# A transformer block on one core: unread products ahead of the set-up, group 0's rotation swapped between engines, its stack on two queues, steps reordered, x loaded later

## The diff under test

Eight products of two constant tiles, whose result nothing reads, run on TensorE as soon as the mask is made, and four more ahead of the first `lat`. In batch 0, group 0, GpSimd multiplies by the cosine, and VectorE, after its shuffle, multiplies by the sine and adds. Six of that group's twelve stack DMAs are issued by ScalarE and six by SyncE. A few steps of the first batch get slots of their own (only their order matters): VectorE takes `sestat` ahead of the first `shuffle` and `qlo` of groups 1 and 2 earlier, TensorE takes `wqk` of group 2 ahead of `seT`, ScalarE takes `senorm` behind `qhi` of group 1. In each batch SyncE issues the load of x behind one stack more, and GpSimd adds the bias to x later (slot 42.5 instead of 35.25).

```diff
@@ -29,23 +29,35 @@
 MAX_UNITS = ((0, 0, 4), (1, 0, 4), (2, 0, 2), (2, 2, 2), (3, 0, 2), (3, 2, 2))
 EXP_UNITS = ((0, 0, 2), (0, 2, 2), (1, 0, 2), (1, 2, 2), (2, 0, 4), (3, 0, 4))
 EXP_LAST = (1, 3, 4, 5)
+STACK = tuple((n, h) for n in range(TERMS) for h in range(GH))
+STACK_SHARES = (STACK[0::2], STACK[1::2])
+SHARED_STACKS = 1
+ROPE_TURNED = (("sin", 0, 0),)
+EARLY_FILLERS = 8
+FILLERS = {("lat", 0, 0): 4}
 PV_WITH = (1, 1, 3, 3)
 UNIT_SLOTS = GROUP_SLOTS / len(MAX_UNITS)
 
 
-PE_AT = {"lat": -20.25, "wqk": -9.25, "max": 0.0, "neg": 11.0, "exp": 13.25, "v": 14.55, "pv": 15.75, "yT": 28.75, "yTT": 53.5, "cproj": 58.5, "wv": -12.2, "seT": 6}
-ACT_AT = {"xth": -30.5, "lat": -22.0, "khi": -12.85, "qhi": -9.6, "neg": 9.57, "exp": 11.74, "y": 22.25, "yTT": 52.85, "apply": 76.25, "wlat": -30, "senorm": -2, "seT": 7, "seh": 7.1}
-DVE_AT = {"xtl": -32.0, "blat": -28.9, "kvrows": -28.8, "slotg": -28.75, "shuffle": -21.3, "cos": -17.25, "qlo": -10.0, "max": -3.11, "negmax": 6.05, "v": 11.5, "yT": 26.15, "cproj": 55.1, "ln": 56.75, "wlat": -29, "wv": -17.0, "sestat": -17.1, "sescale": -9.2, "sel": 8.5}
-POOL_AT = {"sin": -26.06, "add": -23.69, "klo": -21.92, "mask": 2.69, "bias": 35.25}
-SP_AT = {"xt": -52.5, "x": 23.5, "stack": -22.15, "store": 83.25}
-
-
-def order(at, front=(), last=(), join=()):
+PE_AT = {"lat": -20.25, "wqk": -9.25, "max": 0.0, "neg": 11.0, "exp": 13.25, "v": 14.55, "pv": 15.75, "yT": 28.75, "yTT": 53.5, "cproj": 58.5, "wv": -10.384, "seT": 5.624}
+ACT_AT = {"stack": -9.0, "xth": -30.5, "lat": -22.0, "khi": -12.85, "qhi": -9.6, "neg": 9.57, "exp": 11.74, "y": 22.25, "yTT": 52.85, "apply": 76.25, "wlat": -30.402, "senorm": -2.024, "seT": 7, "seh": 9.429}
+DVE_AT = {"xtl": -32.0, "blat": -28.9, "kvrows": -28.8, "slotg": -28.781, "shuffle": -21.3, "cos": -17.25, "qlo": -10.0, "max": -3.11, "negmax": 6.05, "v": 11.5, "yT": 26.15, "cproj": 55.1, "ln": 56.75, "wlat": -30.314, "wv": -17.071, "sestat": -23.24, "sescale": -7.5, "sel": 9.985}
+POOL_AT = {"sin": -26.06, "add": -23.69, "klo": -21.92, "mask": 2.69, "bias": 42.5}
+SP_AT = {"xt": -52.5, "x": 28.5, "stack": -22.15, "store": 83.25}
+
+PE_EARLY = {("lat", 0, 1): -11.099, ("lat", 0, 2): -6.473, ("lat", 0, 3): 2.93, ("wqk", 0, 0): -9.817, ("wqk", 0, 1): -5.784, ("wqk", 0, 2): 5.42, ("v", 0): 14.309}
+ACT_EARLY = {("lat", 0, 1): -17.39, ("lat", 0, 2): -6.025, ("lat", 0, 3): 2.059, ("khi", 0, 0): -14.377, ("khi", 0, 1): -5.841, ("khi", 0, 2): 5.453, ("qhi", 0, 0): -13.3, ("qhi", 0, 1): -4.402, ("qhi", 0, 2): 4.692, ("xth", 1): 1.5, ("stack", 0, 0): -6.105}
+DVE_EARLY = {("shuffle", 0, 0): -18.709, ("shuffle", 0, 1): -12.839, ("shuffle", 0, 2): -6.098, ("cos", 0, 0): -18.483, ("cos", 0, 1): -8.794, ("cos", 0, 2): 0.11, ("qlo", 0, 0): -11.852, ("qlo", 0, 1): -3.193, ("qlo", 0, 2): 3.507, ("xtl", 1): 0.126, ("v", 0): 11.369}
+POOL_EARLY = {("sin", 0, 0): -27.356, ("sin", 0, 1): -14.142, ("sin", 0, 2): -12.276, ("add", 0, 0): -20.727, ("add", 0, 1): -14.137, ("add", 0, 2): -5.746, ("klo", 0, 0): -20.699, ("klo", 0, 1): -12.957, ("klo", 0, 2): -2.743}
+SP_EARLY = {("stack", 0, 0): -23.836, ("stack", 0, 1): -10.032, ("stack", 0, 2): -1.655}
+
+
+def order(at, front=(), last=(), join=(), early={}):
 
     todo = []
 
     def add(slot, step):
-        todo.append((slot + at[step[0]], len(todo), step))
+        todo.append((early.get(step, slot + at[step[0]]), len(todo), step))
 
     for b in range(B):
         for name in at:
@@ -148,7 +160,7 @@
     f32, f32r, bf16, i32 = mybir.dt.float32, mybir.dt.float32r, mybir.dt.bfloat16, mybir.dt.int32
     ALU, ACT, AX = mybir.AluOpType, mybir.ActivationFunctionType, mybir.AxisListType
 
-    pe_steps = order(PE_AT, PE_FRONT, PE_LAST, PE_JOIN)
+    pe_steps = order(PE_AT, PE_FRONT, PE_LAST, PE_JOIN, PE_EARLY)
     slot_of, turn_of, FILLS = fills(pe_steps)
     misc_no = {s: n for n, s in enumerate(s for s in pe_steps if s[0] in MISC_STEPS)}
 
@@ -391,6 +403,12 @@
         read = ("exp", B - 1, g, len(EXP_UNITS) - 1)
         engine.wait_ge(pair_filled[slot(read)], fill_count(read))
 
+    def stack_rows(engine, g, n, h):
+
+        rows = slice(h * L, (h + 1) * L)
+        parts = (slice(1, 3), slice(0, 4, 2), slice(1, 4, 2))[n]
+        engine.dma_start(fp(qks[n * L:(n + 1) * L, g, :, h, :]), fp(stg[g % 2][rows, parts, :])).then_inc(stacked[g], 16)
+
     def group(b, g, done=1):
         return b * G + g + done
 
@@ -407,7 +425,7 @@
     FIRST_SPLITS = (1, 2, 3, 0)
     GBD_DVE, LOW_DVE, BLAT_DVE, ROWS_DVE, STAT_DVE, WV_DVE = 1, 5, 9, 11, 15, 16
     SE_DVE = WV_DVE + 2 + 3 * NEWTON + 1
-    POOL_SETUP = 10
+    MASK_READY, POOL_SETUP = 8, 10
     IN_LAT, IN_SMALL, IN_ROPE, IN_SG, IN_SE, IN_TAIL = 5, 7, 2, 3, 1, 4
     ATTN_CHAIN, COMBINE_CHAIN = G + G + 3 + 1 + 3 * NEWTON, 13
     CHAIN = B * ATTN_CHAIN + B * 2
@@ -499,7 +517,7 @@
                 sp.dma_start(bias_e[i][:, :], a["bias_e"][e, :, :]).then_inc(bias_loaded[i], 16)
                 sp.dma_start(bdb[i][:, :], bcast(a["bd"][e, :, :], [P, DO])).then_inc(bias_loaded[i], 16)
 
-            for st in order(SP_AT, SP_FRONT, SP_LAST, SP_JOIN):
+            for st in order(SP_AT, SP_FRONT, SP_LAST, SP_JOIN, SP_EARLY):
                 name, b = st[:2]
                 if name == "xt":
                     if b >= 2:
@@ -511,20 +529,14 @@
                     sp.wait_ge(se_ready, NC)
                     sp.dma_start(x[b % 2][:, :, :], a["x"][b, :, :].rearrange("(n p) c -> p n c", p=P)).then_inc(x_loaded[b % 2], 16)
                 elif name == "stack":
-                    g, src = st[2], stg[st[2] % 2]
+                    g = st[2]
                     sp.wait_ge(misc_drained, misc_count(("wqk", b, g)))
                     sp.wait_ge(k_low, group(b, g))
                     if b:
                         done = ("exp", b - 1, g, len(EXP_UNITS) - 1)
                         sp.wait_ge(pair_filled[slot(done)], fill_count(done))
-                    for n, w in enumerate((
-                        slice(1, 3),
-                        slice(0, 4, 2),
-                        slice(1, 4, 2),
-                    )):
-                        for h in range(GH):
-                            rows = slice(h * L, (h + 1) * L)
-                            sp.dma_start(fp(qks[n * L:(n + 1) * L, g, :, h, :]), fp(src[rows, w, :])).then_inc(stacked[g], 16)
+                    for n, h in STACK_SHARES[0] if group(b, g, 0) < SHARED_STACKS else STACK:
+                        stack_rows(sp, g, n, h)
                 elif name == "store":
                     sp.wait_ge(applied, b + 1)
                     sp.dma_start(x1_dram[b, :, :], x1[:, :, :]).then_inc(x1_stored, 16)
@@ -663,7 +675,7 @@
             nc.gpsimd.affine_select(out=maskb[:, :, :], in_=maskb[:, :, :], compare_op=ALU.is_ge, fill=MASKED, base=0,
                                     pattern=[[0, GH], [-1, P]], channel_multiplier=1).then_inc(pool_ready, 1)
 
-            pool.wait_ge(pool_ready, 8)
+            pool.wait_ge(pool_ready, MASK_READY)
             nc.gpsimd.memset(va[:, :, :, HD:L], 1.0).then_inc(pool_ready, 1)
             pool.wait_ge(pool_ready, 9)
             nc.gpsimd.memset(fp(qks[KS_ROWS:KS_ROWS + 2, :, 1, :, :]), 1.0).then_inc(pool_ready, 1)
@@ -678,17 +690,23 @@
                                     pattern=[[HD, P // HD], [0, HD]], channel_multiplier=-1).then_inc(gbd_masked, 1)
             pool.wait_ge(in_rope, IN_ROPE * 16)
 
-            for st in order(POOL_AT, POOL_FRONT, POOL_LAST, POOL_JOIN):
+            for st in order(POOL_AT, POOL_FRONT, POOL_LAST, POOL_JOIN, POOL_EARLY):
                 name, b = st[:2]
                 if name == "sin":
                     g = st[2]
-                    pool.wait_ge(shuffled, group(b, g))
-                    nc.gpsimd.tensor_tensor(out=rot[:, :, :], in0=rot[:, :, :], in1=sin2, op=ALU.mult).then_inc(sined, 1)
+                    if st in ROPE_TURNED:
+                        src = ("lat", b, g)
+                        pool.wait_ge(pair_drained[slot(src)], fill_count(src))
+                        nc.gpsimd.tensor_tensor(out=rope[:, :, :], in0=lat[:, :, :], in1=cos2, op=ALU.mult).then_inc(cosed, 1)
+                    else:
+                        pool.wait_ge(shuffled, group(b, g))
+                        nc.gpsimd.tensor_tensor(out=rot[:, :, :], in0=rot[:, :, :], in1=sin2, op=ALU.mult).then_inc(sined, 1)
                 elif name == "add":
                     g = st[2]
-                    pool.wait_ge(sined, group(b, g))
-                    pool.wait_ge(cosed, group(b, g))
-                    nc.gpsimd.tensor_tensor(out=rope[:, :, :], in0=rope[:, :, :], in1=rot[:, :, :], op=ALU.add).then_inc(roped, 1)
+                    if ("sin", b, g) not in ROPE_TURNED:
+                        pool.wait_ge(sined, group(b, g))
+                        pool.wait_ge(cosed, group(b, g))
+                        nc.gpsimd.tensor_tensor(out=rope[:, :, :], in0=rope[:, :, :], in1=rot[:, :, :], op=ALU.add).then_inc(roped, 1)
                 elif name == "klo":
```

(28 more changed lines are left out.)

## What the kernel has to compute

```python
B, T, C, H, L = 8, 512, 256, 16, 32
q, k, v = split(x @ c_attn_w.T + c_attn_b)          # 16 heads of 16
q_lat = q @ q2l_w.T + q2l_b                         # 16 heads of 32
k_lat = k @ kv2l_w.T + kv2l_b
q_lat = q_lat * cos + rotate_half(q_lat) * sin
k_lat = k_lat * cos + rotate_half(k_lat) * sin
att = (q_lat @ wqk_w.T + wqk_b) @ k_lat.T * L ** -0.5
att = softmax(where(causal, att, -inf))
...
x = layernorm(x + attention(x))
slot_embeds = layernorm(slot_embeds) * scale        # also prepared in the set-up
x = layernorm(x + experts(x, slot_embeds))
```

## Where the time went without the edit

| what | value |
|---|---|
| median of 3 runs | 1205.0 us (1203.81 to 1210.03) |
| the profiled execution's own time | 1204.87 us |
| its span in the trace | 1203.1 us |
| TensorE (PE) busy with products | 1147.1 us, 95% |
| VectorE (DVE) busy | 780.1 us, 65% |
| ScalarE (ACT) busy | 662.9 us, 55% |
| GpSimd (POOL) busy | 581.7 us, 48% |
| mean granted TensorE clock | 0.982 |

### Its profile

How to read it: one execution, slowest core, us unless ns; L and a number is a source line. 1 busy time by engine, 2 the same in 40 slices (tenths; PEclk the granted TensorE clock), 3 DMA queues, 4 the chain that set the end, 5 groups by cost and what they waited for, 6 DMA issues and landing times.

```text
span 1203.1 us, 19086 instructions
## 1 busy us (share of the span) xinstructions
PE 1147.1 (95%) x6838; PEld 904.4 (75%) x6870; DVE 780.1 (65%) x1250; ACT 662.9 (55%) x946; POOL 581.7 (48%) x400
## 2 busy tenths in 40 slices
PE   6799999999999999988899999979999999999996
PEld 5566767666666666666788888858888888889885
DVE  5888797979797988765677777654554545523444
ACT  2455566565656565647688777755555555530112
POOL 6456556555656565512666666664444444430000
PEclk9799999999999999999899999999999999999998
DMA  4546454655546454640144335366565455365661
GB/s 134 117 109 156 97 133 98 160 125 145 138 116 153 109 154 94 185 112 19 36 158 160 125 125 186 107 187 211 178 183 153 147 167 174 114 214 158 241 231 53
DMA packets 126670, 170.29 MB, mean 142 GB/s; under 512 B 47041, under 2 KB 77186, under 8 KB 126594
## 3 DMA queue, kind: packets, MB, share of 16 engines
q1 hardware_dynamic: 124498, 168.74, 48.6%
q10 hardware_dynamic: 2096, 0.56, 0.2%
HBM read 72.26 MB, written 37.75 MB: 91 GB/s over the span
## 4 chain that ended last, share of the span: by engine, by line
PE 80%; ACT 8%; DVE 6%; issue 3%; POOL 1%; SPq 1%; DMA 1%; another core or an unknown queue 0%; ACTq 0%; DVEq 0%; POOLq 0%
PE ring L437 11%; PE ring L439 11%; PE ring L438 11%; PE ring L1584 7%; PE tail L1445 6%; PE ring L1434 5%; PE ring L1418 4%; PE tail L437 4%; PE tail L438 4%; PE tail L439 4%; ACT pt L848 3%; PE ring L1467 2%; PE tail L1584 2%; ACT stg L833 2%; PE ring L1521 2%
## 5 line engine op out<-in xcount | busy, mean ns | idle before, releaser
L1137 DVE TENSOR_REDUCE mx<-ring 128x4 f32<-128x512 f32 (+2 forms) x192 | 199.5, 1041 | 72.2 <-PE ring L1421 51.9
L848 ACT ACTIVATE pt<-ring 128x1024 f32<-128x1024 f32 (+1 forms) x192 | 167.4, 881 | 89.6 <-PE ring L1434 89.5
L705 POOL TENSOR_SCALAR_AFFINE_SELECT pt<-pt 128x512 f32<-128x512 f32 x128 | 81.1, 634 | 194.4 <-ACT pt L848 194.4
L1434 PE MATMUL ring<-qks 98*128 98x256 f32 (+3 forms) x512 | 137.5, 372 | 2.9 <-DVE mx L1137 2.0
L1418 PE MATMUL ring<-qks 96*128 96x384 f32 (+3 forms) x512 | 119.6, 336 | 12.4 <-DMA qks<-stg 5.1
L722 POOL TENSOR_TENSOR dl<-e,dh 128x1024 fp32r<-128x1024 f32 x32 | 76.7, 2407 | 94.3 <-ACT e L919 94.3
L746 POOL TENSOR_TENSOR hl<-hid,hh 128x512 fp32r<-128x512 f32 x64 | 82.6, 1302 | 76.5 <-ACT hh L954 76.5
L799 ACT ACTIVATE lat<-ring,blat 128x512 f32<-128x512 f32 x64 | 40.5, 684 | 126.9 <-PE ring L439 124.2
L1434 PEld LDWEIGHTS ring<-qks 98*128 98x128 f32 x512 | 79.5, 191 | 35.5 <-issue 19.6
L1418 PEld LDWEIGHTS ring<-qks 96*128 96x128 f32 x512 | 78.9, 193 | 33.2 <-ACT pt L848 20.4
L1255 DVE SCALAR_TENSOR_TENSOR hid<-ring,bias_e,gate 128x512 f32<-128x512 f32 x64 | 47.8, 747 | 81.6 <-ACT gate L948 52.2
(11 more groups left out here) (241 smaller groups left out, 3062.6 us busy)
## 6 DMA issues: line engine op xcount, KB each, us to landing
qks<-stg SPq DMA_DIRECT2D x384, 128.0 KB, 2.4
c_dram<-c2s SPq DMA_DIRECT2D x32, 512.0 KB, 5.0
c<-c_dram SPq DMA_DIRECT2D x32, 512.0 KB, 6.2
sl_dram<-sls SPq DMA_DIRECT2D x32, 256.0 KB, 3.4
wg<-in_wg SPq DMA_DIRECT2D x16, 512.0 KB, 5.5
wu<-in_wu SPq DMA_DIRECT2D x16, 512.0 KB, 6.1
wd<-in_wd SPq DMA_DIRECT2D x16, 512.0 KB, 6.7
sl<-sl_dram SPq DMA_DIRECT2D x16, 512.0 KB, 4.6
```

The source lines that it names most:

```text
L705: nc.gpsimd.affine_select(out=m, in_=m, compare_op=ALU.is_ge, fill=0.0, base=0, pattern=[[0, GH], [1, P]], channel_multiplier=-1).then_inc ...
L848: nc.scalar.activation(pt[j][:, h:h + heads, 0:n], heads_of(tile, heads, n), ACT.Exp, scale=SCALE).then_inc(empty, 1)
L1137: nc.vector.tensor_reduce(out=mx[:, g, h:h + heads, i], in_=heads_of(tile, heads, (i + 1) * P), axis=AX.X, op=ALU.max).then_inc(empty, 1)
L1434: last = nc.tensor.matmul(scores[:, h, :], qks[0:KS_ROWS + 2, g, 1, h0 + h, j * P:(j + 1) * P], qks[0:KS_ROWS + 2, g, 0, h0 + h, j * P:T], ...
```

## Expected

It took the set-up chain through group 0's rotation and stack, before TensorE is full, as the bound. With 4.7 us off up to the first score product and perhaps 2 behind, it reckoned 1205.0 - 6.5 = 1198.5 us, range 1194.5 to 1203.5.

## Measured

New time over old: 0.9959, so close to no change.

The changed kernel takes 1200.15 us (median of 13 runs, 1195.42 to 1201.02), the one before 1203.98 us in the same comparison (13 runs, 1200.27 to 1210.03). The ratio, estimated over all these runs, is 0.9959, with a 95% interval of 0.9945 to 0.9973: faster by 4.9 us of 1205, somewhere between 3.3 and 6.6. (The two medians by themselves lie 3.8 us apart, also within that interval.) The changed kernel's runs fall into two bunches, six from 1195.4 to 1198.0 us and seven from 1200.2 to 1201.0, and its profile is one of the faster bunch. The profiled execution took 1196.4 us, with a span of 1194.7 us; TensorE is busy 1140.9 us (96%), and VectorE 780.1 us, as before.

A forecast was written before the change was run, and what follows sets the result against it.

The forecast's parts named there:

- The shuffle only a little earlier: Set-up, group 0: VectorE's statistics, about 15.7 to 19.1 us, precede the shuffle, so it starts only about 0.6 us earlier.
- The rotation: Group 0, set-up: sine product and addition on VectorE end rotation near 23.0 instead of 26.8 us; stack starts near 26.9.
- The statistics: VectorE, set-up: moving the statistics ahead of the shuffle clears 3.3 us from between group 0's and group 1's rotation.
- The second queue: Group 0's stack: two queues halve the issuing, but DMA engines are 0.87 to 0.91 busy, so 1 us, not 3.6.
- Behind the first score product: After that product VectorE carries the chain; moved statistics, later seT and TensorE's waits of 1.9, 1.5, 1.3 give perhaps 2 us.
- The x load: Each batch: x issued 7.2 us later; if GpSimd's bias step waits in two batches, 14.4 us return, ending near 1213.
- The sum: Whole kernel: 6.5 us off 1205.0, with 4.7 up to the first score product and perhaps 2 more behind it.
- the 1.2 us that VectorE does more for group 0: Behind the first score product: VectorE's extra group 0 work of 1.2 us, named against the perhaps 2 us gained there.
- The unread products: Set-up, TensorE: raising the early pace saves some 2.4 us on group 0's latents, but the shuffle starts only 0.6 us earlier.

## Looking back

### Why the prediction was right, and where some of its terms were not

The changed kernel runs twelve unread products on TensorE in the set-up, swaps group 0's rotation between VectorE and GpSimd, issues that group's stack (the DMAs that lay out q and k for the score products) from two engines, reorders steps of the first batch, among them VectorE's statistics of the slot embeddings ahead of the first shuffle, and loads x later. The prediction was 1198.5 us with a range of 1194.5 to 1203.5, and a chance of 0.52 that the kernel gets faster by more than 0.5%. It measures 1200.15 us, 0.9959 of before (interval 0.9945 to 0.9973): inside the range, faster, but within 0.5%, the outcome given 0.43 and not the likelier one.

**The main cause** of the outcome is the order of the first batch's steps, together with the swapped rotation that it makes useful. With the steps put back in the old order and all else changed, the ratio is 0.9986 (interval 0.9967 to 1.0006) instead of 0.9959, and with the rotation alone put back it is 0.9974. The rotation swapped alone in the old kernel gives 1.0011. In the pieces below, the old order costs 1.7 us from the latents to the stack (13.08 instead of 11.34) and 2.5 behind the first score product (33.65 instead of 31.15), and the old rotation 3.3 us at the stack's start. The two do not add up, as the swap pays only in the new order. Early latents alone buy little: with the swap alone they came 3.1 us earlier than in the profile before, and group 1's transpose only 1.3. (The intervals are 0.0028 to 0.0045 wide, so two neighbours among the ratios are not told apart by the times; the pieces of the profiles do that.) Cut into pieces by the profiles, one for each kernel (in us; "latents" is when ScalarE takes up group 0's latents, "transpose" that of group 1's row maxima; in the third row 0.9 us of the 15.46 are VectorE's wait for a load):

| kernel | latents | latents to stack | stack to first score | first score to group 1's transpose | transpose at | ratio |
|---|---|---|---|---|---|---|
| before | 18.38 | 12.18 | 9.76 | 33.62 | 73.94 | 1 |
| changed | 15.01 | 11.34 | 9.84 | 31.15 | 67.34 | 0.9959 |
| changed, rotation as before | 14.16 | 15.46 | 9.81 | 31.16 | 70.59 | 0.9974 |
| changed, statistics behind the rotation | 14.03 | 13.12 | 9.87 | 31.16 | 68.18 | 0.9967 |
| changed, stack on one queue | 14.21 | 11.34 | 9.77 | 31.19 | 66.51 | 0.9949 |
| changed, no unread products | 14.85 | 11.31 | 9.87 | 31.17 | 67.20 | 0.9954 |
| changed, steps in the old order | 16.03 | 13.08 | 9.92 | 33.65 | 72.68 | 0.9986 |
| before, rotation swapped | 15.25 | 13.08 | 9.80 | 34.48 | 72.61 | 1.0011 |

Point by point:

- **The shuffle only a little earlier.** The prediction said that VectorE's statistics, now ahead of the shuffle, would let it start 0.6 us earlier however early the latents are. It starts 0.9 us earlier (19.77 to 18.88), held by the statistics as said.
- **The rotation.** It said 23.0 us for its end and 26.9 for the stack's start; these are 22.8 and 26.35. With the old split and the same shuffle start, rotation and stack came 3.1 and 3.3 us later. But it took this for a gain of the swap, and it is one only with the statistics ahead: in the old order VectorE comes to its statistics 4.7 us after the start of its shuffle instead of 2.3 (one product of 1.2 us more, and 0.8 us because the sine product runs beside GpSimd's cosine product), a wait of 1.3 us for ScalarE before group 0's low part of q falls away against that, and the way from latents to stack grows from 12.2 to 13.1 us.
- **The statistics.** It said that their move clears 3.3 us between the rotations of groups 0 and 1. Putting them back costs 0.8 us at the stack's start with latents 1.0 us earlier, so 1.8 us from latents to stack: 1.1 us of waiting for the latents that they had filled, and 0.8 us by which the sine product is slower beside GpSimd's cosine product. The rest is eaten by the later shuffle.
- **The second queue.** It gave it 1 us, less than the 3.6 us of the issues, because the DMA engines were already busy. That was the right reason, carried not far enough: no gain of it is shown. With all twelve issues on one engine the ratio is 0.9949. From first issue to first score product it takes 9.84 us with two queues and 9.77 with one. The trace shows why: the issues end sooner, but a DMA then lands up to 5.4 us after its issue instead of at most 2.5, while the DMA engines move 214 to 225 GB/s (28 to 34 us), against 203 to 207 with one queue. The Trainium skill, page "DMA: Bandwidth & Descriptors", section "Issuing engines are not separate DMA queues", says that DMAs of different engines run on the same 16 DMA engines and that starting them from several "will only save the time on the sequencer it takes to initiate the DMA". These rows agree.
- **Behind the first score product.** The prediction gave 2 us more, by shorter waits of TensorE; 2.5 it was (33.62 to 31.15). With the steps in the old order it is 33.65 again, so the whole of it is the order. But the waits are the smaller part of it. Of the three that it named, 1.9 us for ScalarE's copy of the transposed slot embeddings is 0.4 in the changed order, 1.3 for VectorE's row maxima is 0.4, and 1.5 for a rotation stood ahead of the first score product; a new one, 1.3 us for group 2's rotation, came in. In all the waits fall from 4.2 to 3.5 us. The other 1.9 us are products that run faster: TensorE is busy 29.3 us at a mean granted clock of 0.86 before (29.7 at 0.85 with the old order put back) and 27.4 at 0.92 after, and no lower clock follows the shorter wait for the slot embeddings, in none of the five profiles with the new order, while all three with the old order have it. The prediction had no term for that, so here its size is in part luck. Which of the moved steps does how much of it was not separated.
- **The x load.** The way to 1213 us was that GpSimd's bias step waits for the later x. It did not: none of the eight bias steps shows a wait for it, and the distance between the profiles is 6.6 us in batch 1 and 6.5 in batch 7.
- **The sum.** 6.5 us were predicted, 6.6 stand between the two profiles at 67 us, and 4.9 in the times. The agreement of 6.5 and 6.6 is partly luck: up to the first score product 4.7 us were predicted and 4.1 came, behind it 2 and 2.5, and the 1.2 us that VectorE does more for group 0, which the prediction names beside them, were hardly taken off (4.7 and 2 less 1.2 would be 5.5). Against the times, the term that was mis-sized is the base. The prediction counted from one profile, in which TensorE's products for the latents ran at 0.43 us each until 18.6 us and ScalarE took up group 0's at 18.38. Without any unread product they ran at 0.23 us from the start in the two other profiles taken (taken up at 14.85 and 15.25). An estimate from the table: a kernel of before with latents at 15.25 would start its stack near 27.4 us (15.25 + 12.18), so that the change would win 1.1 us there and 2.5 behind, 3.6 in all, or 4.4 if the piece behind the first score product took 34.48 us as with the swap alone. If the times of both kernels mix such executions, 4.9 us fits, as it lies between 3.6 and 6.6. How often the kernel before runs the one way or the other was not counted, so this share stays an argument.
- **The unread products.** The prediction let them raise the pace and gave them 0.6 us at most, through the shuffle. Taken out, the ratio is 0.9954 against 0.9959, and the transpose 67.20 against 67.34 us: nothing is shown for them.

### What to carry to other kernels

Find the engine whose list of steps stands between two points of the chain, and ask what of its list can be done while it waits anyway: with 3.3 us of statistics ahead of VectorE's shuffle, partly in its wait for the latents, a swap of products was worth 3 us, and with none of the steps moved the same swap cost 0.9 us. Look at TensorE's clock behind a wait, too: an order with shorter waits won more by it than by the waits themselves. A second issuing engine brought nothing here, where one alone keeps the DMA engines at a share of 0.87 to 0.91, and it takes time from the engine that issues (5.2 us of ScalarE here). And where a sum counts from a stretch in which TensorE had not reached full pace, look whether another profile of the same work shows it so.

### What the runs showed of the hardware

- **When TensorE reaches full pace differs between executions of like work.** Without unread products the latents ran at full pace from 11.8 and 12.1 us in two profiles and from 18.6 us in a third. With eight unread products, started at 3.2 us and taking 3.6, the next 32 weight products took 2.16 to 2.18 us in four profiles and 3.94 in a fifth. The granted clock of the profile does not show it: in the kernel before it reads 1.00 from 10 to 20 us, while the products ran at 0.43 us.
- **The granted clock drops near the end of attention in some profiles and not in others**: 0.83 of 2.4 GHz on average from 530 to 540 us in the kernel before, so part of that stretch at 1.2 GHz, and 1.00 in the changed one.
- **The granted clock fell behind the longer wait.** In the kernel before, TensorE was busy 1.7 of the 4 us from 52 to 56 us, and the granted clock was 0.61 from 56 to 58 and 0.54 from 58 to 60 us, so most of these 4 us at 1.2 GHz. In the changed one it was busy 3.3 of the 4 us from 48 to 52 us, and the clock was 1.00, 2.4 GHz, from 44 to 56 us. With the old order put back it was busy 2.2 of the 4 us from 52 to 56, and the clock was 0.50 from 56 to 58. All three profiles with the old order have such a drop between 56 and 60 us; in the five with the new order the clock was 1.00 from 48 to 60 us.
- **VectorE and GpSimd hold each other up on products of two operands.** VectorE's sine product took 1.23 us alone and 2.00 us when GpSimd's cosine product (2.38 us, from 15.44) was under way; GpSimd's sine product took 3.16 us when VectorE's product ran, and 2.38 otherwise. The Trainium skill, page "SBUF — State Buffer", section "SBUF: two separate sides", calls the port pair that the two share an exclusive lock, held for a whole instruction. The trace agrees: started at 16.90 us, the sine product's 2.00 us are 0.9 of waiting up to 17.82 us, where the cosine product ends, and 1.1 of work.
- **ScalarE issues a stack DMA in 0.87 us on average** (5.20 us for six), where SyncE takes 0.60, both issuing at the same time.
